# A new order of the pieces of a fused perceiver block's loop, on all engines at once

## The chip, the cores and the metric

One core of one Trainium2 chip runs the whole kernel in one launch. The metric is the device time of that launch in microseconds. Before the change it is 1856.73 us, the median of three runs (1852.19 to 1857.00).

## The reference

The input is x (64 sequences of 64 rows of 256 values) and a context (64 sequences of 256 rows of 256), all float32. Four steps follow, each with 16 heads of 16 values where it attends:

```
# A: cross attention to the context, softmax over the 256 keys, mask
x = x + softmax(q(ln(x)) k(ctx)^T / 4, masked) v(ctx) @ Wo + bo
# B: linear attention on t = ln(x): q, k, v = t @ Wqkv; phi = elu(. @ proj) + 1 for q, k
x = x + (phi(q) kv * z) @ Wout + bout      # kv = phi(k)^T v, z = 1 / (phi(q) . sum(phi(k)) + 1e-8)
# C: u = ln(x); causal self attention on ln(u) * ln1
y = u + softmax(q k^T / 4, causal) v @ Wproj
# D: 8 experts on n = ln(y) * ln2, each row goes to its best 2 (weights g renormalised)
out = x + y + sum over the 2 of g_e * gelu(n @ W1_e) @ W2_e
```

`ln` takes mean and variance over the 256 values of a row.

## The kernel before, in words

The 4096 rows of x are cut into 32 tiles of 128 rows, two sequences each. The first part of the kernel is a software pipeline over the tiles. Each pass of the loop (`turn`) works on several tiles at once: stage A (cross attention) on one tile, stage B (linear attention) on the one before it, stage C with D's routing (causal attention, router, ranks, sending rows out sorted by expert) on the one before that. Each engine has its own `turn(n)`: a list of pieces, run strictly in that order, one list per engine. `late=-1` in a list means that the piece is done for the tile after the turn's, `late=1` for the tile before. A piece waits by semaphore counts for the pieces of other engines that it needs; `PE_STEPS`, `ACT_STEPS`, `DVE_STEPS` and `POOL_STEPS` name the counted steps in the order of the lists. `in_turns` writes the first turns out, loops over the middle ones (`Fori` from `LAST` on) and writes the last ones out.

The second part has 72 blocks of 128 sorted rows, four at a time: it loads a block, applies its expert, and adds the rows to the output by an indirect DMA. The change doesn't touch it.

On TensorE (lines 960 to 1026) the pieces have different shapes, and use the 128x128 array in different parts. Projections, transposes and the route use all of it (128*128 in the trace). A's scores (`a_scores` L714 and L717, `a_scores_t` L735, `a_less_max` L745) use 32 rows, as four heads lie on 32 partitions each. A's attends (`a_attend`, L764 for k 0 and 1, L772 for k 2 and 3) and B's attends (`b_attend`, L847) use 32 columns, C's attends (`c_attend`, L926 and L933) 64 rows and 32 columns. B's features (L806, L818) use 64 rows and B's kv (L832) 64*64. The small products are cut into pieces: `a_attend` into eight, `b_attend` and `c_attend` into four, the query and key products `b_query_key` (L789) and `c_query_key` (L863) into four. In the old order these pieces alternate with each other and with full-array ones.

The products write to PSUM. G (four banks) holds the scores, R (four banks) all else. `GROUPS` says in which bank of R, or in G (4), each product lands, in the order of the turn; `arrived` and `emptied` make a product wait until the engine named in `EMPTIED` has read the one that was in the bank before. So a place in the list also sets whom a product waits for.

The other engines' pieces that the prediction names: on VectorE `b_out` (L1383 to L1388: an addition, a reciprocal, a product nm), `c_out` (L1429) and `a_out` (L1351), the three norms and their statistics, `a_max` (L1319), and `d_place` (L1472 to L1504, some 20 small steps that place rows among the experts); on ScalarE the exponentials (`a_exp` L1132, `b_exp` L1150, `c_exp` L1178) and copies out of PSUM; on GpSimd `b_cap` (L548, an elementwise minimum), the bias additions, `rstd` (L512), `a_masks`, and `d_send` with two indirect DMAs. GpSimd also folds the norms' weights into the experts' W1 once, at its turn `FIRST["C"]` (`fold_expert_norms`, L508). SyncE loads the context, x and the mask and stores the result.

## Time and profile before

| | |
|---|---|
| median of three runs | 1856.73 us |
| the profiled execution | 1852.49 us |
| its span | 1850.4 us |
| granted TensorE clock, mean | 0.967 |
| TensorE busy (matmul) | 86% of the span |
| TensorE weight loads | 62% |
| VectorE | 58% |
| GpSimd | 34% |
| ScalarE | 33% |

The profile has three stages. Up to about 130 us weights arrive and the pipeline fills. From there to about 1400 us the loop runs; TensorE is busy nine tenths of it. From 1483 us on the expert blocks run. Busy shares are of modelled durations: matmuls overlap, and the start of one to the start of the next is the better measure of what one costs.

### The profile page before, as it was taken

To read this page: it belongs to the slowest core of one execution; us is meant where nothing else is said; L and a number is where in the kernel's file an instruction comes from. 1 tells how busy PE (TensorE), PEld (TensorE's weight loads), DVE (VectorE), ACT (ScalarE), POOL (GpSimd) and SP (SyncE) were. 2 spreads that over 40 slices of the span, in tenths; PEclk is the share of its full clock that TensorE was granted. 3 is DMA by queue.
4 is the path that set the end of the run, shared out by engine and by line. 5 is a ranking of instruction groups with operands and counts; after the bars stand their busy time and mean duration, and the time that the engine had idled before them with its cause. 6 is when DMAs were issued, how large, how long until landed. Compare 5 with 4: busy or idle time off the path is not lost.

```text
span 1850.4 us, 65192 instructions
## 1 busy us (share of the span) xinstructions
PE 1587.5 (86%) x25111; PEld 1141.1 (62%) x25111; DVE 1075.9 (58%) x2953; ACT 603.5 (33%) x1141; POOL 627.3 (34%) x928
## 2 busy tenths in 40 slices
PE   3368899999999999999999999999997489988894
PEld 2256666666666666666666666666665356656553
DVE  2256777777767777777777767777774422222221
ACT  1123333343333333333433333333333133332331
POOL 2332333343333333333433333333333223333333
PEclk9689999999999999999999999999998699999998
DMA  8500001100000000010000000000100023333331
GB/s 300 201 17 18 26 26 34 32 24 24 24 24 24 30 24 24 24 38 29 24 24 24 24 27 27 24 24 24 42 10 11 24 50 50 60 51 54 54 49 19
DMA packets 65468, 76.13 MB, mean 41 GB/s; under 512 B 10220, under 2 KB 62316, under 8 KB 64876
## 3 DMA queue, kind: packets, MB, share of 16 engines
q1 hardware_dynamic: 44160, 38.16, 7.1%
q0 software_dynamic: 13440, 16.93, 5.3%
q10 hardware_dynamic: 7820, 20.35, 3.0%
q8 instruction: 36, 0.59, 0.1%
q14 instruction: 12, 0.10, 0.0%
HBM read 54.30 MB, written 31.74 MB: 46 GB/s over the span
## 4 chain that ended last, share of the span: by engine, by line
PE 61%; DVE 12%; DMA 10%; issue 9%; POOL 4%; ACT 2%; POOLq 1%; SPq 0%; DVEq 0%; ACTq 0%
DMA out<-ctxs,where 9%; PE R L691 6%; PE R L674 6%; PE R L764 4%; PE G L714 4%; PE R L772 4%; POOL eb L548 4%; PE R L681 3%; PE R L789 3%; PE R L1044 3%; DVE recB L1385 3%; DVE recA L1351 3%; PE R L847 3%; PE R L1058 3%; PE R L668 2%
## 5 line engine op out<-in xcount | busy, mean ns | idle before, releaser
L548 POOL TENSOR_SCALAR eb<-eb 128x512 f32<-128x512 f32 x128 | 188.7, 1490 | 251.0 <-ACT eb L1150 250.9
L629 POOL DMA_INDIRECT out<-ctxs,where x72 | 111.7, 1552 | 254.5 <-issue 228.7
L1319 DVE TENSOR_REDUCE minA<-G 128x4 f32<-128x1024 f32 x128 | 150.8, 1220 | 44.0 <-PE G L717 40.6
L1132 ACT ACTIVATE pT<-G,mask_col 128x512 f32<-128x512 f32 x256 | 155.1, 689 | 26.6 <-PE G L745 26.6
L1044 PE MATMUL R<-W,kT 128*128 x288 | 137.5, 610 | 13.2 <-ACT kT L1225 9.8
L681 PE MATMUL R<-ctxs,Wk 128*128 128x512 f32 x256 | 139.8, 629 | 1.7 <-DVE bo_b L1277 0.9
L1058 PE MATMUL R<-W,pT 128*128 x576 | 132.0, 382 | 9.8 <-DVE pT L1549 9.8
L691 PE MATMUL R<-Wv,ctxs 128*128 128x256 f32 x512 | 134.3, 386 | 0.0
L1058 PEld LDWEIGHTS R<-W,pT 128*128 128x128 f32 x576 | 108.0, 190 | 35.6 <-issue 22.6
L1549 DVE COPY pT<-G 128x512 f32<-128x512 f32 x72 | 47.9, 687 | 118.8 <-PE G L1052 118.8
L1150 ACT ACTIVATE eb<-R 128x512 f32<-128x512 f32 x128 | 75.7, 595 | 90.6 <-PE R L818 44.2
L1554 DVE COPY where<-xs 128x1 uint32<-128x1 uint32 x72 | 11.1, 154 | 152.7 <-PE R L1058 106.2
L863 PEld LDWEIGHTS R<-xTC,Wattn 128*128 128x128 f32 x512 | 72.9, 195 | 42.7 <-issue 26.6
L533 POOL COPY mask_col<-maskT 128x4 f32 (+1 forms) x32 | 6.0, 189 | 273.2 <-ACT pT L1132 273.1
L1309 DVE TENSOR_SCALAR qB<-R,bqT,hmask 128x128 f32<-128x128 f32 x128 | 43.7, 405 | 89.5 <-PE R L703 89.5
L691 PEld LDWEIGHTS R<-Wv,ctxs 128*128 128x128 f32 x512 | 88.5, 192 | 7.5 <-issue 0.5
L1044 PEld LDWEIGHTS R<-W,kT 128*128 128x128 f32 x288 | 51.0, 192 | 65.7 <-issue 65.7
L863 PE MATMUL R<-xTC,Wattn 128*128 128x128 f32 x512 | 85.5, 292 | 0.9 <-ACT xTC L1105 0.9
L1105 ACT ACTIVATE xTA<-R 128x256 f32<-128x256 f32 x32 | 12.3, 384 | 225.7 <-PE R L668 225.7
L735 PE MATMUL G<-qB,kT 32*128 32x128 f32 x2048 | 77.6, 289 | 9.0 <-ACT pT L1178 6.5
L764 PEld LDWEIGHTS R<-pT,vS 128*32 128x32 f32 x4096 | 63.4, 110 | 33.8 <-issue 30.1
L764 PE MATMUL R<-pT,vS 128*32 128x64 f32 x4096 | 83.6, 222 | 0.0
(219 smaller groups left out, 3451.4 us busy)
## 6 DMA issues: line engine op xcount, KB each, us to landing
ctxs<-in_ctx SPq DMA_DIRECT2D x64, 256.0 KB, 2.9
sorted_rows<-in_empty_row ACTq DMA_DIRECT2D x1, 9360.0 KB
xs<-sorted_rows SPq DMA_DIRECT2D x72, 130.0 KB, 2.1
W<-in_L_ffn_w ACTq DMA_DIRECT2D x2, 4096.0 KB, 52.2
x_in<-in_x SPq DMA_DIRECT2D x32, 128.0 KB, 2.3
out<-result SPq DMA_DIRECT2D x32, 128.0 KB, 2.7
mask_u<-in_mask_BxS_bf SPq DMA_DIRECT2D x32, 64.0 KB, 3.1
out<-ctxs,where POOLq DMA_INDIRECT x72, 3.8
```

The source lines that it names most:

```text
L548: pool.tensor_scalar(eb[r][:, :], eb[r][:, :], 1.0, None, ALU.min).then_inc(*pool_["B"].tick(f"t{w}{r}"))
L629: pool.indirect_dma_start(out, bass.IndirectOffsetOnAxis(ap=where[v][:, 0:1], axis=0), ye[v][:, :], None, bounds_check=B * SQ - 1, oob_is_ ...
L674: m = pe.matmul(bank(f"{s}.w")[:, 0:D], aT[:, c, :], w[:, c, :], start=c == 0, stop=c == C - 1)
L681: m = pe.matmul(bank(f"A.k{c2}"), Wk[:, c, c2 * P:(c2 + 1) * P], ctxs[:, c, :, :].rearrange("p b k -> p (b k)"), start=c == 0, stop=c == C ...
L691: m = pe.matmul(bank(f"A.v{b}")[:, kh * D:(kh + 1) * D], ctxs[:, c, b, kh * P:(kh + 1) * P], Wv[:, c, :], start=c == 0, stop=c == C - 1)
L735: m = pe.matmul(G[:, j, k * P:(k + 1) * P], kT[r, c, b, kh * P:(kh + 1) * P], qB[r, c, b, :, :].rearrange("p h q -> p (h q)"), start=k == ...
L764: m = pe.matmul(o[32 * j:32 * j + 32, at:at + SQ], vS[:, b, kh * NP_ + 4 * c + j, 2 * h2:2 * h2 + 2, :].rearrange("p g d -> p (g d)"), pT[ ...
L863: m = pe.matmul(bank("C.qk")[:, k * P:(k + 1) * P], Wattn[:, c, k * P:(k + 1) * P], xTC[:, c, :], start=c == 0, stop=c == C - 1)
L1044: m = pe.matmul(ebank[v][1], xTe[v][:, c, :], W1[:, c, bass.ds(expert * FF, FF)], start=c == 0, stop=c == C - 1)
L1058: m = pe.matmul(ebank[v][1][:, 0:D], hTe[v][:, f, :], W2[:, bass.ds(expert * FB + f, 1), :].rearrange("p o n -> p (o n)"), start=f == 0, s ...
L1132: act.activation(pT[:, c, k, :, :], G[:, :, k * P:(k + 1) * P], ACT.Exp, bias=mask_col[:, kh, b:b + 1], scale=-1.0).then_inc(*act_["A"].ti ...
L1319: dve.tensor_reduce(minA[:, c, g, :], G[:, g, :].rearrange("p j (b k) -> p j b k", b=2), AX.X, ALU.min).then_inc(*dve_["A"].tick(f"mx{c}{' ...
```

## The change

All five lists get a new order, with step tables, bank numbers and written-out turns to fit. On TensorE the four pieces of `b_attend` stand together, so do the eight of `a_attend` and three of the four of `c_attend`; the Wo product moves in among the pieces of `c_query_key`. The turn's border is moved too: what stood at the start of the old turn stands at the end of the new one for the next tile (`late=-1`). `LAST` is 5 instead of 4, so one more turn is written out at either end. SyncE loads x ahead of storing and of the mask, and the context after `a_values` of half 0 (`LAST_OF_CTX`). `d_tag` on GpSimd gets one more wait, for `next` of the tile before. No arithmetic changes. The diff, without the step tables:

```diff
-LAST = 4
+LAST = 5
...
-LAST_OF_CTX = "v1"
+LAST_OF_CTX = "v0"
...
+GROUPS = [("C.rt", (3,), 1), ("A.v0", (2,), 0), ("C.mT", (0,), 0), ("C.rk", (3,), 1), ("B.kp", (0, 1), 0),
+          ("A.S1", (4,), 0), ("C.v", (2,), 0), ("B.v", (3,), 0), ("B.qp", (2, 3), 0), ("C.ST", (4,), 0),
+          ("B.kv", (0, 1), 0), ("A.ST0", (4,), 0), ("A.mT1", (0,), 0), ("B.ao", (1,), 0), ("C.PV", (2, 3), 0),
+          ("A.ST1", (4,), 0), ("A.k0", (0,), -1), ("A.xT", (1,), -1), ("B.w", (1,), 0), ("A.q", (2,), -1),
+          ("C.w", (3,), 0), ("A.PV0", (0,), 0), ("A.S0", (4,), -1), ("C.xT", (3,), -1), ("A.k1", (2,), -1),
+          ("C.qk", (3,), -1), ("A.w", (1,), 0), ("A.v1", (0,), -1), ("B.xT", (1,), -1), ("C.S", (4,), -1),
+          ("C.xT4", (3,), 0), ("B.qk", (1,), -1), ("A.mT0", (0,), -1)]
...
@@ -455,9 +454,9 @@
             def turn(n):
                 A, B_, C_ = steps_at(n)
                 A(a_load_ctx)
+                A(a_load_x)
+                C_(c_store, late=3)
                 A(a_load_mask)
-                C_(c_store, late=2)
-                A(a_load_x)
 
             in_turns(sp, turn)
             sp.wait_ge(rows_sent, 16 * TOP * TILES)
@@ -577,6 +576,8 @@
             def d_tag(n):
                 pool.wait_ge(*dve_["C"].done("gate", n))
                 pool.sem_inc(pool_wait_taken, 1)
+                pool.wait_ge(*pool_["C"].done("next", n, 1))
+                pool.sem_inc(pool_wait_taken, 1)
                 for k in range(TOP):
                     last = rows[k][:, D:XW].bitcast(U32)
                     pool.tensor_copy(last[:, 0:1], gix[:, k:k + 1])
@@ -603,22 +604,22 @@
                     fold_expert_norms()
                     pool.wait_ge(rows_cleared, 16)
                     pool.sem_inc(pool_wait_taken, 1)
-                C_(d_rstd, late=1)
-                B_(b_rstd)
+                B_(b_cap, "k", 1)
                 C_(d_sum, late=1)
-                C_(d_copy, late=1)
-                A(a_add_bias)
-                B_(b_cap, "k", 0)
-                B_(b_cap, "k", 1)
                 B_(b_cap, "q", 0)
                 B_(b_cap, "q", 1)
                 A(a_rstd, late=-1)
+                A(a_masks, late=-1)
                 C_(c_keep)
-                B_(b_add_bias)
                 C_(d_tag, late=1)
-                A(a_masks, late=-1)
                 C_(c_rstd, late=-1)
+                C_(d_rstd)
                 C_(d_send, late=1)
+                B_(b_add_bias, late=-1)
+                A(a_add_bias, late=-1)
+                B_(b_rstd, late=-1)
+                C_(d_copy)
+                B_(b_cap, "k", 0, late=-1)
 
             in_turns(pool, turn)
             pool.wait_ge(stored, 16 * (TILES + 1))
@@ -963,25 +964,17 @@
                     pe.wait_ge(weights_in, 16 * NW)
                 if isinstance(n, int) and n == FIRST["C"]:
                     pe.wait_ge(folded, 2 * C)
-                C_(d_x_t, late=1)
+                C_(d_route, late=1)
+                B_(b_query_key, 2)
                 A(a_values, 0, 0)
-                C_(d_route, late=1)
-                A(a_values, 0, 1)
-                C_(c_scores)
-                B_(b_x_t)
-                A(a_values, 1, 0)
-                B_(b_query_key, 0)
-                A(a_max_t, 0)
-                B_(b_query_key, 1)
-                C_(d_rank, late=1)
-                B_(b_query_key, 2)
-                A(a_values, 1, 1)
                 B_(b_query_key, 3)
                 C_(c_max_t)
+                C_(d_rank, late=1)
+                A(a_values, 0, 1)
+                B_(b_key_features)
                 A(a_scores, 1)
-                B_(b_key_features)
+                C_(c_value)
                 B_(b_value)
-                C_(c_value)
                 B_(b_query_features)
                 C_(c_scores_t)
                 B_(b_kv, 0)
@@ -990,40 +983,48 @@
                 B_(b_kv, 3)
                 A(a_scores_t, 0)
                 A(a_less_max, 0)
+                A(a_max_t, 1)
                 B_(b_attend, 0)
+                B_(b_attend, 1)
+                B_(b_attend, 2)
+                B_(b_attend, 3)
                 C_(c_attend, 0)
-                B_(b_attend, 1)
-                A(a_max_t, 1)
-                B_(b_attend, 2)
                 C_(c_attend, 1)
-                B_(b_attend, 3)
                 C_(c_attend, 2)
+                A(a_scores_t, 1)
+                C_(c_attend, 3)
+                A(a_less_max, 1)
                 A(a_keys, 0, 0, late=-1)
-                C_(c_attend, 3)
+                A(a_x_t, late=-1)
+                A(a_keys, 0, 1, late=-1)
                 B_(b_project)
-                A(a_scores_t, 1)
-                A(a_x_t, late=-1)
-                A(a_less_max, 1)
+                A(a_query, late=-1)
+                C_(c_project)
                 A(a_attend, 0, 0)
-                A(a_query, late=-1)
                 A(a_attend, 0, 1)
                 A(a_attend, 0, 2)
-                A(a_keys, 0, 1, late=-1)
                 A(a_attend, 0, 3)
-                C_(c_project)
                 A(a_attend, 1, 0)
+                A(a_attend, 1, 1)
+                A(a_attend, 1, 2)
+                A(a_attend, 1, 3)
                 A(a_scores, 0, late=-1)
-                A(a_attend, 1, 1)
                 C_(c_x_t, late=-1)
                 A(a_keys, 1, 0, late=-1)
                 C_(c_query_key, 0, late=-1)
-                A(a_attend, 1, 2)
+                A(a_project)
                 C_(c_query_key, 1, late=-1)
-                A(a_attend, 1, 3)
+                A(a_values, 1, 0, late=-1)
                 C_(c_query_key, 2, late=-1)
+                C_(c_query_key, 3, late=-1)
                 A(a_keys, 1, 1, late=-1)
-                C_(c_query_key, 3, late=-1)
-                A(a_project)
+                A(a_values, 1, 1, late=-1)
+                B_(b_x_t, late=-1)
+                C_(c_scores, late=-1)
+                C_(d_x_t)
+                B_(b_query_key, 0, late=-1)
+                A(a_max_t, 0, late=-1)
+                B_(b_query_key, 1, late=-1)
 
             in_turns(pe, turn)
             pe.wait_ge(experts_in, 32)
@@ -1187,12 +1188,20 @@
 
             def turn(n):
                 A, B_, C_ = steps_at(n)
+                C_(c_x_t)
+                C_(c_query_key)
                 A(a_values, 1)
+                B_(b_x_t)
+                A(a_keys, 1)
+                C_(d_x_t, late=1)
+                B_(b_query_key)
+                C_(c_max_t)
+                C_(d_gate, late=1)
+                A(a_values, 0)
                 B_(b_exp, "k", 0)
-                C_(d_gate, late=1)
                 B_(b_exp, "k", 1)
+                C_(c_value)
                 B_(b_value)
-                C_(c_value)
                 B_(b_exp, "q", 0)
                 B_(b_exp, "q", 1)
                 C_(c_exp, 0)
@@ -1203,20 +1212,12 @@
                 A(a_exp, 0, 1)
                 A(a_exp, 0, 2)
                 A(a_exp, 0, 3)
+                A(a_exp, 1, 0)
                 A(a_x_t, late=-1)
-                A(a_exp, 1, 0)
                 A(a_exp, 1, 1)
                 A(a_exp, 1, 2)
+                A(a_keys, 0, late=-1)
                 A(a_exp, 1, 3)
-                A(a_keys, 0, late=-1)
-                C_(c_x_t, late=-1)
-                C_(c_query_key, late=-1)
-                A(a_keys, 1, late=-1)
-                C_(d_x_t)
-                A(a_values, 0, late=-1)
-                B_(b_x_t, late=-1)
-                B_(b_query_key, late=-1)
-                C_(c_max_t, late=-1)
 
             in_turns(act, turn)
             with act.Fori(0, BLOCKS // ESLOTS) as i:
@@ -1507,40 +1508,40 @@
                 A, B_, C_ = steps_at(n)
                 if isinstance(n, int) and n == FIRST["C"]:
                     dve.wait_ge(weights_in, 16 * NW)
-                A(a_stats)
-                A(a_max_parts, 1, late=1)
-                B_(b_features, "q", 0, late=1)
-                B_(b_features, "q", 1, late=1)
-                A(a_norm)
-                C_(d_gate, late=2)
-                A(a_max_t, 1, late=1)
-                B_(b_out, late=1)
-                C_(c_out, late=1)
-                A(a_query)
-                B_(b_residual, late=1)
-                C_(c_stats)
-                C_(c_residual, late=1)
-                C_(c_norm)
-                A(a_max, 0, 0)
-                A(a_max, 0, 1)
-                C_(d_stats, late=1)
-                A(a_out, late=1)
-                C_(d_norm, late=1)
-                C_(c_base)
-                C_(c_query)
-                A(a_residual, late=1)
-                B_(b_stats)
-                A(a_max_parts, 0)
-                B_(b_norm)
                 C_(d_top, late=1)
-                C_(c_max)
-                A(a_max_t, 0)
-                C_(c_max_parts)
                 C_(d_place, late=1)
                 A(a_max, 1, 0)
                 A(a_max, 1, 1)
                 B_(b_features, "k", 0)
                 B_(b_features, "k", 1)
+                A(a_max_parts, 1)
+                A(a_stats, late=-1)
+                B_(b_features, "q", 0)
+                B_(b_features, "q", 1)
+                A(a_norm, late=-1)
+                A(a_max_t, 1)
+                C_(d_gate, late=1)
+                C_(c_base)
+                B_(b_out)
+                C_(c_out)
+                A(a_query, late=-1)
+                B_(b_residual)
+                C_(c_residual)
+                C_(c_stats, late=-1)
+                C_(d_stats)
+                C_(c_norm, late=-1)
+                A(a_out)
+                A(a_max, 0, 0, late=-1)
+                A(a_residual)
+                B_(b_stats, late=-1)
+                A(a_max, 0, 1, late=-1)
+                B_(b_norm, late=-1)
+                C_(c_query, late=-1)
+                A(a_max_parts, 0, late=-1)
+                C_(d_norm)
+                C_(c_max, late=-1)
+                A(a_max_t, 0, late=-1)
+                C_(c_max_parts, late=-1)
 
             in_turns(dve, turn)
             with dve.Fori(0, BLOCKS // ESLOTS) as i:
```

## Rows read from the trace of the kernel before

**Rows 1.** The page, busy time by engine.

```profile
PE 1587.5 (86%) x25111; PEld 1141.1 (62%) x25111; DVE 1075.9 (58%) x2953; ACT 603.5 (33%) x1141; POOL 627.3 (34%) x928
```

**Rows 2.** Windows: stretch, length, busy by engine, granted clock, DMA share, GB/s.

```profile
300.00:1300.00 1000.00, 923.38 (x17437) 677.14 (x17427) 721.71 (x2020) 358.84 (x706) 355.67 (x610) 1.00 0.09 27
```

**Rows 3.** Timeline of TensorE: start, us, what [idle before]; a pass's two ends.

```profile
803.17 1.13 PE L674 MATMUL R<-Wout,aTB 128*128 128x256 f32 x4 [1.18 <-DVE aTB L1387]
...
845.50 1.13 PE L674 MATMUL R<-Wout,aTB 128*128 128x256 f32 x4 [1.18 <-DVE aTB L1387]
```

**Rows 4.** Timeline of TensorE: three more waits of that pass.

```profile
820.08 1.13 PE L674 MATMUL R<-Wo,aTA 128*128 128x256 f32 x4 [0.67 <-DVE aTA L1353]
...
834.19 1.16 PE L818 MATMUL R<-qkB,PB 64*128 64x128 f32 x16 [0.56 <-ACT v3S L1110]
...
838.02 1.17 PE L735 MATMUL G<-qB,kT 32*128 32x128 f32 x32 [0.22 <-ACT pT L1178]
```

**Rows 5.** Timeline of TensorE: A's attends alone and in a pair.

```profile
806.03 0.65 PE L764 MATMUL R<-pT,vS 128*32 128x64 f32 x32
806.61 1.16 PE L703 MATMUL R<-xTA,Wq 128*128 128x128 f32 x8
807.70 0.65 PE L764 MATMUL R<-pT,vS 128*32 128x64 f32 x32
808.17 0.62 PE L772 MATMUL R<-pT,ones_p 128*32 128x128 f32 x16
808.72 1.12 PE L681 MATMUL R<-ctxs,Wk 128*128 128x512 f32 x2
809.78 0.64 PE L772 MATMUL R<-pT,ones_p 128*32 128x128 f32 x16
810.35 1.13 PE L674 MATMUL R<-Wproj,aTC 128*128 128x256 f32 x4
```

**Rows 6.** Timeline of TensorE: full-array pieces between attends, and among their like.

```profile
816.18 0.71 PE L863 MATMUL R<-xTC,Wattn 128*128 128x128 f32 x4
816.82 0.65 PE L772 MATMUL R<-pT,ones_p 128*32 128x128 f32 x16
...
826.16 0.61 PE L789 MATMUL R<-xTB,Wqkv 128*128 128x128 f32 x4
826.60 0.22 PE L723 MATMUL R<-ident_b,nmA 128*128 128x128 bf16 x1
```

**Rows 7.** Timeline of TensorE in the fill: two pieces of B's attend together.

```profile
119.50 0.65 PE L847 MATMUL R<-qpS,kvs 128*32 128x64 f32 x32
120.08 1.13 PE L681 MATMUL R<-ctxs,Wk 128*128 128x512 f32 x2
```

**Rows 8.** Timeline of TensorE: attends of B and C in turn.

```profile
840.06 0.43 PE L847 MATMUL R<-qpS,kvs 128*32 128x64 f32 x16 [0.64 <-DVE qpS L1375]
840.42 0.46 PE L926 MATMUL R<-pT,v3S 64*32 64x64 f32 x32
840.80 0.43 PE L847 MATMUL R<-qpS,kvs 128*32 128x64 f32 x16
```

**Rows 9.** Timeline of VectorE: B's out after its attends.

```profile
842.77 0.43 DVE L1383 TENSOR_SCALAR recB<-R 128x256 f32<-128x256 f32 x1 [1.05 <-PE R L847]
843.23 1.75 DVE L1385 RECIPROCAL recB<-recB 128x256 f32<-128x256 f32 x1
```

**Rows 10.** Timeline of ScalarE: A's four exponentials.

```profile
839.45 2.42 ACT L1132 ACTIVATE pT<-G,mask_col 128x512 f32<-128x512 f32 x4 [0.38 <-PE G L745]
```

**Rows 11.** Timeline of TensorE: q of tiles 2 and 31, the first expert block.

```profile
126.54 1.16 PE L703 MATMUL R<-xTA,Wq 128*128 128x128 f32 x8
...
1357.28 1.16 PE L703 MATMUL R<-xTA,Wq 128*128 128x128 f32 x8
...
1483.08 0.69 PE L1036 MATMUL G<-ident,xs 128*128 128x128 f32 x2 [11.99 <-DMA xs<-sorted_rows]
```

**Rows 12.** Timeline of GpSimd: folding the norm into W1.

```profile
78.85 21.22 POOL L508 TENSOR_SCALAR W<-W,ln2T 128x4096 f32<-128x4096 f32 x2 [0.34 <-DMA W<-in_L_ffn_w]
```

More of the change, by code:

```diff
@@ L78 @@
     "A": {
-        0: ["bn", "ag", "ve", "xn", "qB", "mx0a", "mx0b", "hi0", "rest0", "mid0", "lo0", "me0", "mx1a", "mx1b"],
-        1: ["hi1", "rest1", "mid1", "lo1", "me1", "rc", "nm", "x1"],
+        -1: ["bn", "ag", "ve", "xn", "qB", "mx0a", "mx0b", "hi0", "rest0", "mid0", "lo0", "me0"],
+        0: ["mx1a", "mx1b", "hi1", "rest1", "mid1", "lo1", "me1", "rc", "nm", "x1"],
     },
     "B": {
-        0: ["bn", "ag", "ve", "xn", "kf0", "kf1"],
-        1: ["qf0", "qf1", "den", "rc", "nm", "x2"],
+        -1: ["bn", "ag", "ve", "xn"],
+        0: ["kf0", "kf1", "qf0", "qf1", "den", "rc", "nm", "x2"],
     },
     "C": {
-        0: ["bn", "ag", "ve", "xn", "h", "qB", "mx", "hi", "rest", "mid", "lo"],
-        1: ["rc", "nm", "x3", "bn4", "ag4", "ve4", "xn4", "top", "dl", "ix", "oh", "rk", "over", "new", "cum",
-            "skip", "ahead", "hop", "hopped", "picked", "pages", "pos", "unused"],
-        2: ["g1", "g2", "gate"],
+        -1: ["bn", "ag", "ve", "xn", "qB", "mx", "hi", "rest", "mid", "lo"],
+        0: ["h", "rc", "nm", "x3", "bn4", "ag4", "ve4", "xn4"],
+        1: ["top", "dl", "ix", "oh", "rk", "over", "new", "cum", "skip", "ahead", "hop", "hopped", "picked",
+            "pages", "pos", "unused", "g1", "g2", "gate"],
     },
@@ L95 @@
     "A": {
[L96 to L97 removed]
+        -1: ["rs", "mr", "mc", "xb"],
     },
     "B": {
[L100 removed]
+        -1: ["xb", "rs", "tk0"],
+        0: ["tk1", "tq0", "tq1"],
     },
@@ L103 @@
         -1: ["rs"],
[L104 to L119 removed]
+        0: ["xc", "rs4", "cp"],
+        1: ["sum", "tag", "next"],
+    },
+}
+LAST_OF_CTX = "v0"
[6 more added lines that the diff above has]
+          ("C.xT4", (3,), 0), ("B.qk", (1,), -1), ("A.mT0", (0,), -1)]
 EPE_STEPS = ["xT", "up", "hT", "down"]
```

37 lines of the change are left out of this document (12 added, 25 removed).

## The prediction

> **What bounds the kernel now.** The page's busy shares come first [rows 1]: the reader sees TensorE at 86% and no other engine over 58%. The share is an average over three stages, so the table of windows comes second [rows 2]: between 300 and 1300 us TensorE is busy 92% at the full clock (PEclk 1.00), VectorE 72%, ScalarE and GpSimd 36%, and the DMA engines 9%. Third is TensorE's row in order of time. One pass of the loop, from one Wout product to the next, takes 845.50 − 803.17 = 42.33 us [rows 3]. I count TensorE's time from the start of a piece to the start of the next, since its ends are modelled; a piece without a row of its own is measured the same way in the same pass. Its idle pieces in a pass are few [rows 3, 4]: 1.18 before the Wout product and 0.67 before the Wo product (both wait for VectorE's nm), 0.56 before b_query_features (ScalarE's copy of C's v out of the shared bank), 0.22 before a_scores_t 0 (C's exponentials must empty G), 0.64 before b_attend 0 (qpS). A pass is TensorE's own work plus these five stalls. Start to start the five cost 1.25 + 0.83 + 0.63 + 0.29 + 0.71 = 3.71 us beyond what the same pieces take unstalled, so 38.62 us are work.
>
> **Terms 1: changes of tile form.** A piece has a form, the part of the array that it uses (128*128, 32*128, 64*32 and so on in the rows). In the timeline a form change costs time at both sides. L764 ahead of q takes 806.61 − 806.03 = 0.58; ahead of L772, which has its form, 808.17 − 807.70 = 0.47: leaving a form costs 0.11. L772 takes 0.55 after L764 and 810.35 − 809.78 = 0.57 between two full-array pieces: entering costs 0.02 [rows 5]. A full-array L863 between two attend pieces takes 816.82 − 816.18 = 0.64, a full-array L789 among its like 826.60 − 826.16 = 0.44 [rows 6]: 0.20 for the array to leave one form and take up the other. A lone piece inside another form thus costs 0.33, or 0.165 a change.
>
> I counted the changes in one pass of both orders: 39 before, 21 after, hence 18 × 0.165 = 3.0 us less. By pieces:
> - A's eight attend pieces stand alone or in pairs now (4.55 in sum); in one run they take 4 × 0.45 + 4 × 0.44 + 0.02 + 0.11 = 3.68. Saved 0.87.
> - B's four take 0.36 each, 1.44 [rows 8]. In the fill two of them stand together and take 120.08 − 119.50 = 0.58 [rows 7], so a further one costs 0.22; four take about 1.03. Saved 0.41.
> - C's first three take 0.38 each [rows 8]; together 1.15 less two changes of 0.16: saved 0.33. The fourth still stands alone, between a_scores_t 1 and a_less_max 1.
> - The full-array pieces that stood between them (k0 twice, Wout, Wproj, q, four C.qk, transposes, Wo) lose 0.05 to 0.20 each, 1.45 in all.
> Sum 3.06; the pass has 35.55 us of work left. Bounds: nothing, if joined pieces keep their gaps, and 18 × 0.20 = 3.6.
>
> The Trainium skill, "TensorE: Matmul & The Clock Gate", Part 3, "What overlaps and what doesn't", says that a weight load overlaps running matmuls only where its row group differs. All attend pieces of A use all rows, so by that rule a joined piece would wait for its weights as a lone one does, this term would be near 0 and the time the second rival's. The trace disagrees: L764's weights change inside the run and the run goes on at 0.47 for 32.
>
> **Terms 2: the stalls.** I walked one pass of the new order with the rows' durations, engine by engine; these points decide.
> - Wout product: from VectorE's first step of B's out to the product are 845.50 − 842.77 = 2.73, 1.75 of it the reciprocal [rows 3, 9], and 0.27 to notice the attends' end: 3.0. Now only one C piece, half of k0 and another C piece stand between (1.8). After: C's three, a_scores_t 1, C's fourth, less_max 1, k0, xT, k0: 4.7. The 1.25 go.
> - Wproj product and q (q's bank is C.PV's): C's out follows with a reciprocal of its own, 2.1 in all, and is done 5.0 to 5.2 after B's attends end; q stands at 5.5, Wproj at 6.4. No stall, by 0.3.
> - Wo product: out of A takes about 2.45 after the last attend; S0, C.xT, k1 and a quarter of C.qk (1.29 + 0.27 + 0.86 + 0.44 = 2.87) stand between. The 0.83 go. What is late next: DVE must be free, i.e. C's residual, C.stats, D.stats and C.norm done; they end 0.5 earlier.
> - b_query_features: it waits as now for the copy of a V bank ahead of it, 0.6 stays. a_scores_t 0: C's exponentials, 0.29 stays.
> - b_attend 0: from b_query_features (834.19) to b_attend (840.06) runs one chain that the change leaves alone (two exps, GpSimd's two caps, qf1) [rows 4, 8]: 5.87. TensorE gets there after 1.10 + 1.39 + 1.07 + 0.29 + 0.97 + 0.34 + 0.16 = 5.3, with max_t 1 now ahead of it: 0.57 stays.
> - a_scores_t 1 needs A's four exponentials, 2.42 of ScalarE and done 2.88 after a_less_max 0's start [rows 10]. Their cover is nearly gone: 0.34 + 0.16 + 0.57 + 1.03 + 0.82 = 2.92. I take 0.05, bounds 0 and 0.4.
> - GpSimd: a_masks now stands ahead of c_keep, tag, C's and D's rstd, the sends (2.8), two bias adds and B's rstd, and waits for A's last exponential. Behind it all waits B.norm, hence B.xT. I get GpSimd there at 33.4 of the pass, B.norm's end at 34.0, TensorE at B.xT at 34.0: bounds 0 and 1.0. The new wait for "next" (tag behind it) was released a pass before: under 0.2 of GpSimd, which is busy 36%.
> - VectorE's place chain starts when the ranks are there (2.6 of the pass), ends at 5.8, when S1 ends too. VectorE works 0.722 × 42.33 = 30.6 a pass [rows 2]; its idle shrinks from 11.8 to some 6.
> Stalls left: 0.63 + 0.29 + 0.57 + 0.05 = 1.54, plus 0.1 for the near misses. Pass: 35.55 + 1.65 = 37.2 us.
>
> **Terms 3: the ends.** From tile 2's q at 126.54 to tile 31's at 1357.28 are 29 passes, 1230.7 us, which is 29 × 42.33 + 3.1 [rows 11]. After: 29 × 37.2 + 3.1 = 1081.9, saving 148.8. Fill: GpSimd's 21.2 us of folding W1 [rows 12] starts at 78.85 and hides today partly behind A; in the new order B's rstd and its first cap come ahead of it, so it starts near 94 while TensorE runs on to B's features, and kv of tile 0 comes near 117 against 114.7: +2, bounds −5 and +12. Drain: 125.8 us from tile 31's q to the first expert block [rows 11], two of its turns still well filled: −6, bounds −12 and +3. One more turn is written out at each end instead of looped; loop turns show no gap at their border (42.33 each), so 0, at most 3. SP's order, the earlier load of ctx and the bank numbers are inside the walk: 0. The expert part isn't touched.
>
> Sum on the profiled execution (1852.5 us, span 1850.4): 1852.5 − 148.8 + 2 − 6 = 1699.7. The runs' median is 1856.7, 4 above it; half of that added: 1702 us.
>
> **Rivals.**
> 1. Cover gone in several places: seven waits have under 0.5 us in hand (q's bank, the Wo product, a_scores_t 1, B.xT, D.xT, the ranks, B.norm). For it: VectorE and GpSimd run strictly in order, so one late item delays the next, and VectorE goes to 82% busy. Against: each margin is from rows. With 0.3 lost at each, a pass takes 39.3: 1702 + 29 × 2.1 = 1763.
> 2. It doesn't do what it says: joined pieces keep their gaps. Only the stalls' 2.1 go, a pass takes 40.2: 1702 + 29 × 3.0 = 1789. Against it are [rows 5, 7].
> 3. Slower: VectorE's waits don't shrink. Each of its waits is for a TensorE result, and bunched pieces give results in bunches: it idles through A's 3.7 us of attends, then owes out, max, residual, stats, two norms and the query in a row before B.xT and C's scores. The price is its idle beyond 6 us; from 11.2 on (30.6 + 11.8 = 42.4) the change has lost. At 12.2 a pass takes 42.8: 1702 + 29 × 5.6 = 1864.
> 4. Better than forecast: the two stalls that I keep (qf's chain, b_query_features) shrink too, since GpSimd's other work moved away from the caps: a pass of 36.0, 1702 − 29 × 1.2 = 1667.
>
> **How the numbers follow.** Forecast 0.58, rival 1 0.23, rival 2 0.04, rival 3 0.06, rival 4 0.09. The forecast's own range is 1685 to 1730 (pass 36.8 to 38, ends −5 to +8). The range reaches into rivals 4 and 1: 1668 to 1780. A measurement of this kernel can tell 0.3% (6 us) from no change. Faster by more than that: all but rival 3 and a part of the tail, 0.92; within 0.02; slower 0.06.
>
> **What would show it.** After: the two Wout starts 37.2 apart; L764 and L772 in one row of about 3.7 us; no idle before L674 three times over; the idle before L818, L735 and L847 still near 0.5, 0.2, 0.5; form changes 21. Wrong if TensorE shows idle time before L668 B.xT or L735 of a_scores_t 1 above 0.5, released by GpSimd's mvB or ScalarE's pT; if L863 still takes 0.64; or if kv of tile 0 comes after 125.

## The result, and the profile after

| | before | after |
|---|---|---|
| device time, median of the runs | 1856.67 us | 1721.57 us (4 runs, 1719.62 to 1727.68) |
| profiled execution, its span | 1852.49, 1850.4 us | 1721.81, 1720.0 us |
| mean granted clock | 0.967 | 0.957 |

The ratio is 0.9283 with a 95% interval of 0.9256 to 0.9310: the changed kernel is 135 us faster. The forecast was 1702 us, with a range of 1668 to 1780.

The line below is from the page of the changed kernel, busy time by engine; it answers to [rows 1].

```profile
PE 1505.3 (88%) x25111; PEld 1140.2 (66%) x25111; DVE 1031.3 (60%) x2953; ACT 602.6 (35%) x1141; POOL 629.7 (37%) x928
```

All 25111 matmuls are still there, in 82 us less of TensorE's busy time: products of joined pieces overlap more. The other engines' busy time moves by less than 5%. Next the table of windows of the changed kernel, with the columns of [rows 2]: length, busy by engine from TensorE to GpSimd, granted clock, DMA share, GB/s.

```profile
300.00:1200.00 900.00, 867.31 (x17900) 684.56 (x17890) 706.33 (x2041) 366.41 (x720) 365.98 (x625) 1.00 0.09 30
```

TensorE is now busy 96% of this stretch (92% before) and VectorE 78% (72%), at the same full clock. The next fence is TensorE's timeline in one steady pass of the changed kernel: start, length, piece, and in brackets the idle time before it with what ended it. It answers to [rows 3 to 6, 8].

```profile
705.66 1.03 PE L675 MATMUL R<-Wout,aTB 128*128 128x256 f32 x4
...
707.42 1.03 PE L675 MATMUL R<-Wproj,aTC 128*128 128x256 f32 x4
708.38 1.10 PE L765 MATMUL R<-pT,vS 128*32 128x64 f32 x64
709.29 1.06 PE L773 MATMUL R<-pT,ones_p 128*32 128x128 f32 x32
...
712.05 1.15 PE L715 MATMUL G<-kT,qB 32*128 32x256 f32 x16
...
714.48 0.61 PE L864 MATMUL R<-xTC,Wattn 128*128 128x128 f32 x4
714.92 1.03 PE L675 MATMUL R<-Wo,aTA 128*128 128x256 f32 x4
...
731.23 1.16 PE L819 MATMUL R<-qkB,PB 64*128 64x128 f32 x16 [0.66 <-ACT v L1111]
...
735.06 1.17 PE L736 MATMUL G<-qB,kT 32*128 32x128 f32 x32 [0.22 <-ACT pT L1179]
...
737.10 1.10 PE L848 MATMUL R<-qpS,kvs 128*32 128x64 f32 x64 [0.49 <-DVE qpS L1376]
738.13 0.80 PE L927 MATMUL R<-pT,v3S 64*32 64x64 f32 x60
...
738.79 0.48 PE L934 MATMUL R<-pT,ones_p 64*32 64x128 f32 x14
739.21 1.17 PE L736 MATMUL G<-qB,kT 32*128 32x128 f32 x32
740.31 0.45 PE L934 MATMUL R<-pT,ones_p 64*32 64x128 f32 x16
740.69 0.40 PE L746 MATMUL G<-maxA,pick_a 6*128 6x256 bf16 x8
...
743.06 1.03 PE L675 MATMUL R<-Wout,aTB 128*128 128x256 f32 x4
```

What to read in it: the two Wout products start 743.06 − 705.66 = 37.40 apart, where it was 42.33 [rows 3]. A's eight attend pieces run from 708.38 to 712.05, 3.67 us for what took 4.55. None of the three L675 products has an idle time. The three stalls that were kept stand in front of L819, L736 and L848. And L864, a full-array piece, takes 714.92 − 714.48 = 0.44 among its like, where a lone one took 0.64 [rows 6].

The time by parts, from the starts of q of tiles 2 and 31 and of the first expert block [rows 11]:

| part | before | after | change | forecast |
|---|---|---|---|---|
| start to q of tile 2 | 126.5 | 131.4 | +4.9 | +2 |
| 29 passes | 1230.7 | 1098.7 | −132.0 | −148.8 |
| q of tile 31 to the first expert block | 125.8 | 124.9 | −0.9 | −6 |
| expert part | 367.3 | 364.9 | −2.4 | 0 |

Of the 29 passes, 24 take 37.40; the first five take 38.9, 43.1, 40.2, 40.1 and 38.75, 14.1 us above that in sum. They are the turns that are written out and, in the last of the five, the loop's code on its first round. Before the change the excess over 29 steady passes was 3.1.

In a steady pass TensorE's row has 21 changes of form where it had 39, as forecast (counted with one form for all pieces of 32 rows or fewer). Of the 4.93 us that the pass is shorter, 2.79 are TensorE's own work (38.62 before, 35.83 now) and 2.14 are stalls (3.71 before, 1.57 now).

### The profile page after: what moved, and what is told of

Read it like the earlier page. It is cut to its first block, busy times and chain, and to the rows that moved or that the text cites. A ratio compares the mean times of both kernels' runs of the same rounds, so it can differ in the third digit from the quotient of the medians.

```text
span 1720.0 us, 64975 instructions
## 1 busy us (share of the span) xinstructions
PE 1505.3 (88%) x25111; PEld 1140.2 (66%) x25111; DVE 1031.3 (60%) x2953; ACT 602.6 (35%) x1141; POOL 629.7 (37%) x928
## 4 chain that ended last, share of the span: by engine, by line
PE 61%; DMA 16%; issue 11%; POOL 5%; DVE 3%; ACT 2%; POOLq 1%; SPq 0%; ACTq 0%; DVEq 0%
DMA out<-ctxs,where 15%; PE R L682 7%; PE R L692 6%; PE R L675 5%; PE G L715 4%; PE R L765 4%; PE R L790 4%; PE R L864 3%; PE R L773 3%; POOL eb L547 3%; PE G L736 2%; PE R L669 2%; PE R L848 2%; PE R L807 2%; PE R L819 2%
## 5 line engine op out<-in xcount | busy, mean ns | idle before, releaser
L1133 ACT ACTIVATE pT<-G,mask_col 128x512 f32<-128x512 f32 x256 | 162.0, 689 | 123.0 <-PE G L746 123.0
L1059 PE MATMUL R<-W,pT 128*128 x576 | 132.0, 382 | 9.8 <-DVE pT L1550 9.8
L1151 ACT ACTIVATE eb<-R 128x512 f32<-128x512 f32 x128 | 69.7, 595 | 85.3 <-PE R L819 42.2
L736 PE MATMUL G<-qB,kT 32*128 32x128 f32 x2048 | 79.0, 293 | 12.8 <-ACT pT L1179 6.5
L864 PEld LDWEIGHTS R<-xTC,Wattn 128*128 128x128 f32 x512 | 73.1, 195 | 19.2 <-ACT xTC L1106 14.8
L1106 ACT ACTIVATE xTC<-R 128x256 f32<-128x256 f32 x32 | 12.3, 384 | 208.8 <-PE R L669 208.8
L1310 DVE TENSOR_SCALAR qB<-R,bqT,hmask 128x128 f32<-128x128 f32 x128 | 43.7, 403 | 67.1 <-PE R L704 67.1
L736 PEld LDWEIGHTS G<-qB,kT 32*128 32x128 f32 x2048 | 67.3, 195 | 22.2 <-issue 22.2
L1231 ACT ACTIVATE pT<-R 128x512 f32<-128x512 f32 x72 | 43.0, 597 | 103.0 <-PE R L1045 103.0
L790 PE MATMUL R<-xTB,Wqkv 128*128 128x128 f32 x512 | 78.3, 283 | 0.5 <-ACT xTB L1106 0.5
```

Source lines behind the costliest of these rows:

```text
L736: m = pe.matmul(G[:, j, k * P:(k + 1) * P], kT[r, c, b, kh * P:(kh + 1) * P], qB[r, c, b, :, :].rearrange("p h q -> p (h q)"), start=k == ...
L790: m = pe.matmul(bank("B.qk")[:, k * P:(k + 1) * P], Wqkv[:, c, k * P:(k + 1) * P], xTB[:, c, :], start=c == 0, stop=c == C - 1)
L864: m = pe.matmul(bank("C.qk")[:, k * P:(k + 1) * P], Wattn[:, c, k * P:(k + 1) * P], xTC[:, c, :], start=c == 0, stop=c == C - 1)
L1059: m = pe.matmul(ebank[v][1][:, 0:D], hTe[v][:, f, :], W2[:, bass.ds(expert * FB + f, 1), :].rearrange("p o n -> p (o n)"), start=f == 0, s ...
L1133: act.activation(pT[:, c, k, :, :], G[:, :, k * P:(k + 1) * P], ACT.Exp, bias=mask_col[:, kh, b:b + 1], scale=-1.0).then_inc(*act_["A"].ti ...
```

## Experiments

Each experiment's pass is measured as above, from steady turns. The kernel before ran again beside each group, at 1853.4 to 1856.1 us.

**B's and C's attends apart again** (e1, the changed kernel with one edit):

```diff
-B_(b_attend, 0)  B_(b_attend, 1)  B_(b_attend, 2)  B_(b_attend, 3)
-C_(c_attend, 0)  C_(c_attend, 1)  C_(c_attend, 2)
+B_(b_attend, 0)  C_(c_attend, 0)  B_(b_attend, 1)  C_(c_attend, 1)
+B_(b_attend, 2)  C_(c_attend, 2)  B_(b_attend, 3)
```

> The changed kernel with B's and C's attends alternating again as before (B0 C0 B1 C1 B2 C2 B3), all else as changed. Theory (each change of tile form costs 0.14 to 0.165 us of TensorE, and the joined run of C's pieces is held back by the rate at which its instructions come, 17 ns a product, once some 30 are through): five more changes cost 0.75, C's pieces apart win back 0.25, a pass takes 37.9 instead of 37.4, the whole 1722 + 31 x 0.5 = 1737 us. Form costs alone, C's run not held back: 38.15 a pass, 1745. Rival (the gain came from the removed stalls, joined pieces are no cheaper): 37.4 a pass, 1722.

1751.25 us, ratio 0.9450 (0.9416 to 0.9485), pass 38.46: +1.06. TensorE's timeline of this kernel:

```profile
825.76 0.43 PE L848 MATMUL R<-qpS,kvs 128*32 128x64 f32 x16 [0.50 <-DVE qpS L1376]
826.12 0.46 PE L927 MATMUL R<-pT,v3S 64*32 64x64 f32 x32
...
828.35 1.17 PE L736 MATMUL G<-qB,kT 32*128 32x128 f32 x32
```

The seven pieces take 828.35 − 825.76 = 2.59 where they took 739.21 − 737.10 = 2.11: +0.49 for five changes of form, or 0.10 each, so the joined form is real. It is what the theory with the held-back run put for the pieces alone (0.50). The rest of the +1.06 is new stalls. B's attends are now through 2.59 after the start of the first of them where it was 1.03, and A.xT, whose bank B's nm has to empty, starts later (+0.29); the Wout product (+0.12) and q (+0.10) follow. The price of a later B was in no theory.

**The fourth of C's attends joined too** (e2):

```diff
-A(a_scores_t, 1)
 C_(c_attend, 3)
+A(a_scores_t, 1)
```

> The changed kernel with C's fourth attend piece moved ahead of A's second scores_t, so that all four stand in one run; two changes of form fewer. Form costs alone: a lone piece takes 0.38, in the run 0.11, a pass takes 37.13, the whole 1713 us. If the run is held back by the rate of its instructions (17 ns a product, 8 products): 0.24 less, near 1714. Rival (order matters only through waits): 37.4, 1722, or more if a_less_max 1 then waits.

1711.15 us, ratio 0.9232 (0.9202 to 0.9262), pass 37.13: −0.27, as expected. Two form changes go, and C's run with its fourth piece takes 0.16 less, a_scores_t 1 takes 0.11 less. The sum is as expected, its parts are not: the fourth piece was to take 0.11 in the run and takes 0.21. The changed kernel had left these 10 us on the table.

**A's eight attends joined in the kernel before, TensorE's order alone** (e3; `GROUPS` follows the new order, with the same banks):

```diff
+A(a_query, late=-1)  A(a_keys, 0, 1, late=-1)  C_(c_project)
 A(a_attend, 0, 0)
-A(a_query, late=-1)
 A(a_attend, 0, 1)
 ...
-A(a_keys, 0, 1, late=-1)
 ...
 A(a_attend, 1, 3)
+A(a_scores, 0, late=-1)  C_(c_x_t, late=-1)  A(a_keys, 1, 0, late=-1)
+C_(c_query_key, 0, late=-1)  C_(c_query_key, 1, late=-1)  C_(c_query_key, 2, late=-1)
```

> The kernel before with one thing done alone: on TensorE A's eight attend pieces stand in one run behind q, k0 and Wproj; VectorE's order stays. Ten changes of form fewer, 1.65 us of TensorE's work a pass. But VectorE takes A's scores' minimum (needs S0, now behind the run) ahead of A's out, so the Wo product waits about 1.9 us instead of 0.8. Theory: pass 42.33 - 1.65 + 1.1 = 41.8, whole 1840 us. Rival (joined pieces are no cheaper): 43.4 a pass, 1890. If the wait doesn't grow: 40.7, 1805.

1904.58 us, ratio 1.0278 (1.0233 to 1.0323): slower. The run of A itself takes 797.98 − 794.31 = 3.67, as in the changed kernel, but of the 26 passes behind the first three 9 take 42.95 and 17 take 44.6. TensorE's timeline, VectorE's timeline and two rows of the table of windows of this kernel:

```profile
793.25 1.13 PE L674 MATMUL R<-Wproj,aTC 128*128 128x256 f32 x4 [0.60 <-DVE qB L1309]
794.31 1.10 PE L764 MATMUL R<-pT,vS 128*32 128x64 f32 x64
...
805.09 1.55 PE L674 MATMUL R<-Wo,aTA 128*128 128x256 f32 x4 [1.88 <-DVE aTA L1353]
...
806.86 1.92 PE L691 MATMUL R<-Wv,ctxs 128*128 128x256 f32 x4
...
809.18 1.11 PE L691 MATMUL R<-Wv,ctxs 128*128 128x256 f32 x4
```

```profile
799.39 2.36 DVE L1319 TENSOR_REDUCE minA<-G 128x4 f32<-128x1024 f32 x2 [3.47 <-PE G L717]
...
802.74 1.76 DVE L1351 RECIPROCAL recA<-R 128x256 f32<-128x256 f32 x1
```

```profile
806.00:809.00 3.00, 3.00 (x11) 2.44 (x10) 1.75 (x8) 0.38 (x1) 0.42 (x1) 0.50 0.00 0
809.00:812.00 3.00, 3.00 (x45) 2.51 (x46) 2.01 (x9) 0.60 (x1) 1.92 (x4) 0.99 0.00 0
```

Three costs took more than the gain. VectorE has idled 3.47 us when S0 comes; its order then has the 2.36 us of a_max ahead of A's out, so Wo waits 1.88 (expected 1.9). Wproj waits 0.60 for its bank, which q holds until VectorE has copied it (not expected). And behind the 1.88 us of idle time the granted clock stands at 0.50 for the next 3 us (1.2 GHz instead of 2.4): four L691 products take 1.92 at 806.86 and 1.11 at 809.18. That is the second kind of pass, 1.7 us longer. The 9 passes of 42.95 have the same stall of 1.88 and stay at the full clock. At 42.95 throughout the kernel would still have lost 0.6 a pass; the low clock, 17 times 1.7, makes about 29 of the 51 us.

**The same with VectorE's order moved along** (e4):

```diff
+C_(d_stats, late=1)
+A(a_out, late=1)
 A(a_max, 0, 0)
 A(a_max, 0, 1)
-C_(d_stats, late=1)
-A(a_out, late=1)
```

> As e3, and VectorE does D's stats and A's out ahead of A's minimum. Theory: the 1.65 us of form changes stay, and the wait of the Wo product (0.83) goes: pass 42.33 - 1.65 - 0.83 = 39.85, whole 1857 - 31 x 2.5 = 1780 us. Rival (VectorE is late elsewhere, the scores' minimum then delays max_t and the scores): 41 or more.

1812.7 us, ratio 0.9774 (0.9740 to 0.9807), pass 40.82. TensorE's timeline of this kernel:

```profile
787.36 1.13 PE L674 MATMUL R<-Wproj,aTC 128*128 128x256 f32 x4 [0.60 <-DVE qB L1309]
797.17 1.03 PE L674 MATMUL R<-Wo,aTA 128*128 128x256 f32 x4
```

Wo's wait is gone, before's 0.83 with it, and in the loop so is the low clock. What is missing against the expectation is the wait for the bank (0.76 start to start, and 0.21 at q). Without these two, 42.33 − 0.83 − 40.82 + 0.97 = 1.65 is what the form changes gave. The edit takes ten of them out of a pass; at the prediction's 0.165 that is 1.65.

**The Wout product behind a_less_max 1 in the kernel before** (e5), and **the same with A.xT in bank 1 instead of 2** (e10):

```diff
-B_(b_project)
 A(a_scores_t, 1)
 A(a_x_t, late=-1)
 A(a_less_max, 1)
+B_(b_project)
```

> The kernel before with one thing done alone: TensorE's Wout product moved from ahead of A's second scores_t to behind a_less_max 1; the number of form changes stays. Theory: the stall of 1.25 us ahead of it is covered by scores_t, a transpose and less_max, and nothing else comes late: a pass takes 41.1, the whole 1857 - 31 x 1.25 = 1818 us. Rival (stalls don't matter, only form changes): 42.3, 1857. Rival (the stall turns up elsewhere, as B's residual and C's norm come later): 41.5 to 42.3.

> As e5 (the kernel before, Wout product behind a_less_max 1), with A.xT in bank 1 instead of 2, so that it waits for B's out and no longer for C's. In e5 the transpose waited 2.20 us for C's out through bank 2, and the clock fell behind it. Theory: Wout's stall of 1.25 us goes and nothing takes its place, the clock stays: a pass takes 41.1, the whole 1818 us. Rival (the place itself is wrong, not the bank): above 1857.

e5: 1932.01 us, ratio 1.0418 (1.0390 to 1.0446), passes of some 45.2. Wout's own stall is gone, and a larger one stands ahead of it, as TensorE's timeline of e5 shows:

```profile
842.66 0.44 PE L668 MATMUL R<-ident,xnA 128*128 128x128 f32 x2 [2.20 <-DVE aTC L1431]
843.03 0.40 PE L745 MATMUL G<-maxA,pick_a 6*128 6x256 bf16 x8
843.36 2.07 PE L674 MATMUL R<-Wout,aTB 128*128 128x256 f32 x4
```

A.xT's bank is the one that C's products used last; without Wout in front of it, A.xT reaches the bank before C's nm has read it. After the 2.20 us Wout runs at the low clock again (2.07 for what takes 1.13).

e10: 1842.67 us, ratio 0.9916 (0.9888 to 0.9943), pass 41.7: one bank number makes a kernel of 1932 us one of 1843. The gain is 0.65 of Wout's 1.25. TensorE's timeline of e10 shows where the rest is:

```profile
798.02 0.44 PE L668 MATMUL R<-ident,xnA 128*128 128x128 f32 x2
...
798.93 1.13 PE L674 MATMUL R<-Wout,aTB 128*128 128x256 f32 x4
...
800.23 0.65 PE L764 MATMUL R<-pT,vS 128*32 128x64 f32 x32 [0.17 <-DVE aTC L1431]
```

A.xT stands 1.25 behind the start of a_scores_t 1 (796.77) where it stood 1.10 behind it before, and waits for B's nm, which empties bank 1. Wout, which now shares that bank, stands 0.54 behind a_less_max where 0.33 are enough, and waits for ScalarE's copy of A.xT. The first attend of A stands 1.30 behind Wout instead of 1.06, and waits for C's nm. These 0.15, 0.21 and 0.24 are the missing 0.60: three small waits by way of banks for one large one.

**One more reciprocal in B's out** (e8, the changed kernel; the result isn't used):

```diff
+dve.reciprocal(aTB[:, :, :].rearrange("p c t -> p (c t)"), o[:, D:2 * D])
 dve.reciprocal(recB[:, :], recB[:, :]).then_inc(*dve_["B"].tick("rc"))
```

> The changed kernel with one more reciprocal of 1.75 us on VectorE ahead of B's out, result unused. It measures how much cover VectorE's chain has. By the trace of the changed kernel nm of B ends 0.9 before the transpose that waits for its bank, nm of C 0.75 before q, and VectorE idles 1.7 right behind. Theory: what exceeds the cover reaches TensorE, about 1.0 of the 1.8: a pass takes 38.45, the whole 1755 us. Rival (VectorE bounds the loop, all of it counts): 39.2, 1777. Rival (cover is ample): 37.4, 1722.

1749.22 us, ratio 0.9441 (0.9414 to 0.9468), pass 38.53: 1.13 of the added 1.75 us show, so B's out had about 0.6 in hand. The wait isn't Wout's but A.xT's, for the bank that B's nm empties, as TensorE's timeline of this kernel shows:

```profile
831.63 0.44 PE L669 MATMUL R<-ident,xnA 128*128 128x128 f32 x2 [0.69 <-DVE aTB L1389]
```

**The fold of W1 in four parts** (e6), one in each of turns 1 to 4 between the two parts of A's masks on GpSimd (n in the diff is the tile, one ahead of the turn):

```diff
-                if isinstance(n, int) and n == FIRST["C"]:
-                    fold_expert_norms()
...
+                if isinstance(n, int) and FOLD_AT < n <= FOLD_AT + 4:
+                    fold_expert_norms(n - FOLD_AT - 1)
```

> The changed kernel with GpSimd's folding of the norm into W1 cut into four parts of 5.3 us, one in each of turns 1 to 4, where GpSimd otherwise waits for A's last exponential (7.9 us idle). Theory: TensorE's 21.8 us of idle time ahead of the first kv (120.5 us) goes, it starts near 100; the loop's later passes stay 37.4: whole 1722 - 20 = 1702 us. If the parts delay the mask column and the norms behind it, 1 to 2 us a turn are given back: 1708. Rival (the fill is bound by DMA, not by GpSimd): 1720.

1707.34 us, ratio 0.9213 (0.9192 to 0.9234). TensorE's timeline, of the changed kernel first and then of this one, at b_kv of tile 0:

```profile
120.46 1.93 PE L833 MATMUL R<-v,kpS 64*64 64x32 f32 x64 [21.82 <-DVE kpS L1376]
```

```profile
98.37 1.14 PE L837 MATMUL R<-v,kpS 64*64 64x32 f32 x64 [1.02 <-ACT eb L1155]
```

The 21.8 us are gone, and q of tile 2 comes at 108.4 instead of 131.4. Of these 23 us 14 arrive at the end, by the medians: the next passes take 41.9, 42.4, 42.9, 43.7 and 38.6, 8.3 us more than the changed kernel's. That is near the 1708 that was expected if the parts delay what stands behind them; whether they do, or the lower clock of these passes does it (0.96 here, 0.98 there), isn't separated.

**The three big loads issued in turns 1, 2 and 3** (e7, on top of e6; in the changed kernel TensorE idles 22.26 us before a_less_max at 71.26, behind the norm of an x that lands 29 us after its issue while the big transfers run):

```diff
+            def big_load(n):
+                if n == 1:
                     act.dma_start(W1[:, :, :], w1.rearrange("(c p) n -> p c n", p=P))
...
+                if n == 2:
                     act.dma_start(sorted_d.rearrange("(s p) n -> s p n", p=P),
...
+                if n == 3:
                     act.dma_start(W2[:, :, :], w2.rearrange("(f p) n -> p f n", p=P))
```

> As e6, and the three big transfers of the start (W1 4 MB, W2 4 MB, clearing the sorted rows 9 MB) are issued by ScalarE in turns 1, 3 and 2 instead of at the start. Theory: tile 1's context and x, issued near 37 us, no longer queue behind them, so TensorE's 22.3 us of idle time ahead of a_less_max at 71 goes; the loop's contexts are needed some 13 us after their issue and hide the transfers: whole 1702 - 22 = 1680 us. Rival (the transfers delay the loop's x and contexts, or their issue holds ScalarE): 1695 or more.

1697.7 us, ratio 0.9161 (0.9130 to 0.9193): 10 us less than e6 instead of 22. q of tile 1 comes 22 us earlier than there, and more than half of it is lost again: the passes from q of tile 1 to that of tile 7 take 11 us more. TensorE idles in the middle of an attend's products, waiting for nothing that the trace shows, while a transfer is under way; TensorE's timeline of this kernel, the longest of them:

```profile
99.46 1.08 PE L770 MATMUL R<-pT,vS 128*32 128x64 f32 x32 [4.30 <-issue]
```

**Two fewer turns written out** (e9, the changed kernel; the same edit on ScalarE, VectorE and GpSimd):

```diff
-            in_turns(pe, turn)
+            in_turns(pe, turn, 3)
```

> The changed kernel with TensorE, ScalarE, VectorE and GpSimd looping from turn 3 on instead of 5, so two turns fewer are written out at the front; order and banks as changed. In the trace of the changed kernel the passes just behind the fill take 43.1, 40.2, 40.1 and 38.8 us, with TensorE idle in the middle of runs of attends (2.0, 1.6, 1.4, 0.9 us, released by nothing that the profile shows), and the loop's later passes 37.4. Theory (a piece of code costs this the first time it is run, as its instructions are fetched): two such turns fewer, 6 to 9 us, whole 1714 us. Rival (the pipeline's filling sets these passes): 1722.

1721.39 us, ratio 0.9279 (0.9258 to 0.9300): no change in the total. TensorE's waits between 130 and 340 us of the changed kernel (total, times, longest), and the instruction queue in the same stretch (packets, MB, share):

```profile
PE R L927 <- issue: 3.6, 2, 2.0
PE R L765 <- issue: 3.4, 4, 1.5
PE R L934 <- issue: 2.7, 2, 1.4
PE R L848 <- issue: 1.1, 3, 0.4
PE R L773 <- issue: 0.5, 1, 0.5
```

```profile
q8 instruction: 27, 0.44, 0.8%
```

both of e9:

```profile
PE R L927 <- issue: 3.7, 2, 1.8
PE R L765 <- issue: 0.7, 1, 0.7
PE R L848 <- issue: 0.4, 1, 0.4
```

```profile
q8 instruction: 15, 0.25, 0.5%
```

and both of the kernel before:

```profile
PE R L847 <- issue: 5.5, 5, 1.7
```

```profile
q8 instruction: 19, 0.31, 0.6%
```

So such waits are not new, but the changed kernel has twice as much of them.

The "issue" waits fall from 11.3 to 4.8 us with the written-out turns, the first passes take 38.5, 40.9, 37.5 and 37.4, 9.5 us less in sum, and the first expert block stands at 1347.4 instead of 1355.1. The 7.7 us don't reach the end: the expert part takes 371.4 where it took 364.9. Its instructions are the same. GpSimd's indirect stores (1.55 us each, some 3.3 between) stand 4.91 us apart in e9 and 4.83 in the changed kernel, and over the 71 intervals that is 6 of these 6.5 us. In both kernels TensorE is ahead of them at first, at 18.44 us for four blocks, seven times in the changed kernel and five times in e9, and then mostly needs 19 to 20.5 (from TensorE's first transpose of a group to the next group's). Over all kernels of this study, whose code for this part is the same, it takes 364.9 to 371.4. Why the stores come at different paces is open.

**All together.** e12b is the changed kernel with e2, e6 and TensorE, ScalarE and VectorE looping from turn 3; e12 has e7's later loads as well, and ScalarE looping from turn 4.

> The changed kernel with what helped so far, save the later transfers: C's attends in one run (e2), the folding in four parts (e6), TensorE, ScalarE and VectorE looping from turn 3 (e9; GpSimd still from 5). Theory: the gains add: 1707 - 8 - 7 = 1692 us, passes of 37.13.

> As e12b_all_no_loads, and the three big transfers in turns 1 to 3 (e7), ScalarE looping from turn 4. In e7 they gained 10 us instead of 22, as TensorE then idled 3 to 4 us four times in the middle of runs while they went on. If those are instructions fetched beside the transfers, shorter code keeps more of the gain: 1698 - 8 - 10 = 1680 us. If not: 1686 or more.

e12b: 1696.81 us, ratio 0.9143 (0.9124 to 0.9163), 5 above the expected 1692. e12: 1688.78 us, ratio 0.9099 (0.9080 to 0.9118), the fastest kernel of this study, 33 us below the changed one, and 9 short of what I expected. The "issue" waits did shrink with the shorter code, from 25.7 us in the first 340 of e7 to 17.1, but the longest is still 4.3. And between q of tiles 2 and 7 TensorE stands at the low clock for 24 us, in e7 for 7.

## Why the prediction was right, and where it was off

**Form changes: right.** Forecast 35.55 us of work in a pass; measured 37.40 less 1.57 of stalls, 35.83. A's eight attends: forecast 3.68, measured 3.67. B's four: forecast 1.03, measured 738.13 − 737.10 = 1.03. e4 gave 1.65 for ten changes, which is 0.165 each. All 18 together gave 2.79, or 0.155 each. Where C's pieces are among them the price is lower: 0.10 in e1 and 0.135 in e2. The Trainium skill, "TensorEngine Tiling (Array Packing)", section on key properties, says that a change of tiling mode drains TensorE; the trace agrees in that a change costs time, 0.10 to 0.165 us here, and cannot show the draining itself. It also bears on rival 2, which would have had the joined pieces keep their gaps: it fell on the first row of the run.

**One term of it was mis-sized: C's.** Joining C's first three was to save 0.33, in a run of 0.82; the run takes 739.21 − 738.13 = 1.08, so 0.07 was saved (three lone ones took 1.15). The rows say which piece it is. The two L927 pieces take some 0.6 where they took 0.76 alone, as forecast. The L934 piece behind them was to lose its change too; its last 14 products alone take 739.21 − 738.79 = 0.42, while the same piece standing by itself between other forms takes 740.69 − 740.31 = 0.38 with its 16. So these products come more slowly behind the others than alone, by as much as the saved change was worth. e2 puts one more such piece there for 0.21. The 0.26 is most of what the pass's work exceeded the forecast by (0.28). What holds them back no run shows. The theory in e1 and e2, a fixed 17 ns a product in a long run, is not it as it stands: in e2 16 more products took 0.21, or 13 ns each.

**The stalls: right.** No idle time before Wout, Wproj and Wo, as forecast; the three that were kept are 0.73, 0.29 and 0.56 start to start (forecast 0.63, 0.29, 0.57), and a_scores_t 1, B.xT and D.xT have none in the steady loop. Rival 1, cover gone, didn't happen, but e8 and e1 show how near it stood: 1.75 us more of VectorE's work in B's out cost 1.13, and B's products ending 1.56 us later cost 0.57 beyond what the pieces themselves took. It was the wait for A.xT's bank that decided there, which the prediction's list of near misses lacks; apart from q's bank it looked at whether data was ready and took banks as "inside the walk".

**Rival 3, slower, has its own experiment.** Its mechanism is that VectorE idles through A's joined pieces and then owes everything at once. e3 is that: 3.47 us idle, then a_max ahead of A's out, and 1904.6 us. e4 shows that VectorE's place for A's out decides it. The changed kernel moves that place, and the bank numbers, together with TensorE's order; VectorE stands at 78% of the loop (29.4 us a pass, where the forecast kept 30.6), and this rival doesn't apply to it. In the rival's own working the limit of 11.2 and the sum 30.6 + 11.8 = 42.4 don't agree; 11.8 is the one that fits. So the gain is not "pieces together" alone: A's pieces together lose 51 us while VectorE keeps its order (e3) and gain 41 when it follows (e4), with the old banks, and 0.97 a pass still lost to waits for them.

**The ends: three terms off, all in one direction.** Of the 22.1 us between the sum, 1699.7, and the profiled 1721.8 they make 19.0; the steady pass adds 29 × 0.2 = 5.8, and the expert part and the rest take off 2.7.
- The first passes: the sum kept their excess at 3.1 and put one more written-out turn at 0, at most 3. The excess is 14.1: +11.0. By e9, where two turns fewer take 9.5 off it, a written-out turn costs 4.7, so that somewhat under half of the 11.0 is the turn that was added and the rest is the 3.1 that was carried over unchanged. I read from [rows 3] that a *loop's* border costs nothing, and took it for a turn that runs once. The "issue" waits show that it isn't: 11.3 us of them between 130 and 340, 5.5 before the change and 4.8 in e9. They go with the instruction queue's packets (27, 19 and 15), so that code arriving late is the likely cause; no run took the fetch away by itself, so it is argued and not shown. The longest of the waits also took the clock down. TensorE's timeline of the changed kernel and a row of its table of windows:

```profile
205.13 0.24 PE L927 MATMUL R<-pT,v3S 64*32 64x64 f32 x2 [2.04 <-issue]
```

```profile
208.00:211.00 3.00, 3.00 (x13) 1.50 (x6) 2.18 (x2) 0.83 (x2) 0.00 (x0) 0.50 0.00 0
```

From 206.1 to 212.9 the granted clock is 0.50, and what TensorE does in this time takes 3.1 us more than in a steady pass. That is more than half of what this pass, 43.1, exceeds 37.40 by, and 3.1 of the 11.0.
- Fill: forecast +2 with b_kv of tile 0 near 117, measured +4.9 with it at 120.46. The fold started at 96.91 and not near 94; the following row of GpSimd's timeline after answers to [rows 12]. That TensorE waits there for the fold and nothing else is what e6 shows.

```profile
96.91 21.22 POOL L507 TENSOR_SCALAR W<-W,ln2T 128x4096 f32<-128x4096 f32 x2
```

- Drain: forecast −6, measured −0.9. The forecast took 6 us from "two turns still well filled" without a walk of them. The longest of TensorE's waits in the last turns is

```profile
PE R L669 <- DVE rows L1296: 7.3, 1, 7.3
```

It was 3.1 before; the bunched order waits longer for VectorE's normalized rows of D. But all waits of the drain together are 30.1 us and were 27.7, and e6, whose last turns are the same and have this wait too (7.1), drains in 120.3 us, 5.5 less than before the change. What differs is the clock. The drain in the table of windows, of the changed kernel and then of e6:

```profile
1230.00:1355.00 125.00, 82.84 (x1557) 63.33 (x1555) 66.53 (x226) 28.33 (x59) 41.25 (x88) 0.77 0.05 18
```

```profile
1215.00:1335.60 120.60, 77.84 (x1558) 60.58 (x1556) 66.48 (x226) 28.63 (x59) 41.26 (x88) 0.84 0.06 19
```

In the nine profiles of the new order the drain takes 124.9 to 126.6 us where its granted clock is 0.76 to 0.79 (the changed kernel, e1, e7, e9), and 119.6 to 121.9 where it is 0.82 to 0.84 (e2, e6, e8, e12b, e12). So the −6 was about right for the second kind, and which kind an execution is the forecast could not know. That the clock is the whole of it no run isolates.

So the mechanism, its size in the loop and the range held; the point value was 20 us low, nearly all of it outside the steady loop.

## What to carry to other kernels

Count form changes of the array as an instruction of its own: here 0.10 to 0.165 us each. When pieces of one form are joined, move forward the steps that consume their results on the engine behind them, and look again at which products share a bank. The join of A's pieces alone made the kernel 2.8% slower, with VectorE's order moved along 2.3% faster, and a product moved without and with a new bank number made it 4.2% slower and 0.8% faster. Price what runs once (written-out turns, fill, drain) by walking it, not by the loop's rows, and look at the clock there: it made 19 of the 22 us of error. There, too, an idle time was worth less than its length: of 23 us gained ahead of tile 2, 14 arrived at the end.
